# Layer norm of batch 0 and the first weight split placed among the heads of the self attention

## The diff under test

The first batch's norm leaves `norm_project` and goes into `attend`, for the self attention alone. A tile takes the heads from 20+5c on (c = 0 to 7): x and z are loaded two heads ahead, z is turned in head 20+5c, the statistics follow in the next head, offset, normalization, gain and shift in the heads up to the fourth, and x1 is turned and split in the fifth; so heads 25, 30, ... 55 turn a z and an x1. The turned tiles use the three banks of the score blocks. The query weights are loaded in heads 4 to 7 and split in heads 10 to 14. `norm_project` starts with `src[0]` and the first split weights in SBUF. Its other rows, from batch 1 on, are as before.

```diff
-def attend(nc, stage, causal, ident, tri, scr, z_t, den):
+def attend(nc, stage, causal, ident, tri, scr, z_t, den, norm=None):
+    BASE = {20 + 5 * c: c for c in range(NC)} if norm else {}
...
+        def beside(n, later):
+            return BASE.get(n - later)
...
+            yield "row", 0
+            for n in range(HEADS):
+                for k in range(NE):
+                    if k == FIRST and n + 1 < HEADS:
+                        yield "row", n + 1
+                    if k == FIRST and norm and n == 18:
+                        yield "den", 0
+                    if k == FIRST and beside(n, 0) is not None:
+                        yield "z", beside(n, 0)
+                    if k == FIRST and beside(n, 5) is not None:
+                        yield "x1", beside(n, 5)
+                    yield n, k
...                                              # SyncE, at the end of a head
+                if norm:
+                    norm_rows(n)                 # loads and stores of the tile, its weights
...                                              # TensorE, causal_head(n)
                 if n + 1 < HEADS:
                     turn_max(n + 1)
+                turn_norm(n)                     # den once, z (4 transposes), x1 (4 transposes)
                 max_tiles(n + 2, EARLY[0])
...                                              # ScalarE, ahead of exps(n, k)
+                    if norm:
+                        norm_ops(n, k)           # k = 2: abs, normalize, abs; k = FIRST: x1 hi
...                                              # GpSimd
+                if beside(n, 2) is not None:
+                    norm_offset(beside(n, 2))
+                if beside(n, 4) is not None:
+                    norm_gain(beside(n, 4))
                 if causal:
                     for i in TILES[0]:
                         cut(n, i)
                     add_pair(n, 0)
+                    if beside(n, 4) is not None:
+                        norm_shift(beside(n, 4))
                     for i in TILES[1]:
                         cut(n, i)
...                                              # VectorE
                 if n + 1 < HEADS:
                     max_rows(n + 1)
+                if norm:
+                    norm_early(n)                # reciprocals, z times 1/den, bn_stats, x1 lo
                 for group in EARLY:
                     reduce_tiles(n + 2, group)
+                if norm:
+                    norm_late(n)                 # weight split, masks, residual, bn_aggr
...                                              # norm_project, SyncE
             sp.dma_start(den_sb, den).then_inc(den_in, 16)
-            for c in range(2):
-                load_tile(0, c)
+            load_tile(1, 0)
+            sp.dma_start(sel_sb[:, :, :], sel).then_inc(consts_in, 16)
+            sp.dma_start(iota_sb[:, :], iota).then_inc(consts_in, 16)
+            load_w(0)
             sp.dma_start(g_sb[:, :], g_row.partition_broadcast(P)).then_inc(norm_in, 16)
             sp.dma_start(b_sb[:, :], b_row.partition_broadcast(P)).then_inc(norm_in, 16)
-            load_w(0)
-            for c in range(2, R):
-                load_tile(0, c)
...
+            load_keep(0, 0)
+            load_source(0, 0)
             load_tile(1, 1)
             load_keep(0, 1)
+            load_source(0, 1)
+            load_w(1)
...                                              # norm_project, TensorE
             turn_den()
-            pe.wait_ge(rden_done, 1)
-            for c in range(NC):
-                turn_z(0, c)
-                if c >= 4:
-                    turn_x1(0, c - 4)
             for b in range(B):
                 for j in range(STEPS):
                     step(b, j)
...                                              # norm_project, GpSimd
-            for c in range(NC):
-                offset(0, c)
-                if c:
-                    gain_shift(0, c - 1)
-            gain_shift(0, NC - 1)
             mask_source(0, 0)
             mask_source(0, 1)
```

More of the change, by code:

```diff
@@ L389, in attend @@
     E_BANKS = 3
-    READY = 3
+    READY = 5 if norm else 3
     EARLY = ((0, 1), (2, 3), (7,)) if causal else ((0,), (1,), (2,), (3,))
@@ L448, in attend @@
         tri_sb = s.sb("tri", [P, S]) if causal else None
+        if norm:
+            w_raw = s.sb("w_raw", [P, ND, D])
+            x = [s.sb(f"x{i}", [P, D]) for i in range(2)]
+            z = s.sb("z", [P, ND, P])
+            abs_out = s.sb("abs", [P, D])
+            g_sb, b_sb = s.sb("gain", [P, D]), s.sb("shift", [P, D])
+            abs_sum = [s.sb(f"abs_sum{i}", [P, 2]) for i in range(2)]
+            stats = [s.sb(f"stats{i}", [P, 6]) for i in range(2)]
+            mv = [s.sb(f"mv{i}", [P, 2]) for i in range(2)]
+            rs = [s.sb(f"rs{i}", [P, 4]) for i in range(2)]
+            neg_half, minus = s.sb("neg_half", [P, 1]), s.sb("minus", [P, 1])
+            den_sb = s.sb("den", [H, S])
+            rden = s.sb("rden", [P, NC, H])
         mx = [s.wide(f"mx{i}") for i in range(2)]
@@ L467, in attend @@
         z_out = [s.sem(f"z_out{i}") for i in range(2)]
+        if norm:
+            w_in, w_hi_done, w_lo_done = s.sem("w_in"), s.sem("w_hi_done"), s.sem("w_lo_done")
+            norm_in, x_in, z_in = s.sem("norm_in"), [s.sem(f"x_in{i}") for i in range(2)], s.sem("z_in")
+            den_in, den_turned, rden_done = s.sem("den_in"), s.sem("den_turned"), s.sem("rden_done")
+            abs_done, keep0_done = s.sem("abs_done"), s.sem("keep0_done")
+            abs1_done, keep1_done = s.sem("abs1_done"), s.sem("keep1_done")
+            z_turned, zn_done, y_done = s.sem("z_turned"), s.sem("zn_done"), s.sem("y_done")
+            stats_done, mv_done, ve_done = s.sem("stats_done"), s.sem("mv_done"), s.sem("ve_done")
+            rstd_done, negated, offset_done = s.sem("rstd_done"), s.sem("negated"), s.sem("offset_done")
+            xn_done, gained, x1_done = s.sem("xn_done"), s.sem("gained"), s.sem("x1_done")
+            x1_turned, x1t_hi, x1t_lo = s.sem("x1_turned"), s.sem("x1t_hi"), s.sem("x1t_lo")
+            x1_out, mask_out = [s.sem(f"x1_out{i}") for i in range(2)], s.sem("mask_out")
+        def beside(n, later):
+            return BASE.get(n - later)
         def mx_order():
@@ L490, in scores, with bank_order, bank_of @@
             return mx[buffer][:, at + a:at + z]
[L492 to L498, removed]
-        def turned(n):
[L502 to L509, removed]
+        def bank_order():
+            yield "row", 0
[10 more added lines that the diff above has]
+                    yield n, k
+        users = list(bank_order())
+        user_number = {user: i for i, user in enumerate(users)}
+        def bank_of(*user):
+            return et[user_number[user] % E_BANKS]
+        def turned(n):
+            return bank_of("row", n)[0:NC, 0:P]
         def weights(n, i, a, z):
@@ L546, in store, with load_tile, norm_rows @@
                 sp.dma_start(den[n, :].rearrange("(r x) -> r x", r=HPG), acc_sb[n % 2][0:P:DK, 2 * P:]).then_inc(z_out[n % 2], 16)
+            def load_tile(c):
+                if c >= 2:
+                    sp.wait_ge(x1_out[c % 2], 16 * (c // 2))
+                    sp.wait_ge(x1_turned, c - 1)
+                    sp.wait_ge(abs1_done, c - 1)
+                sp.dma_start(x[c % 2][:, :], norm.x_rows[0, c * P:(c + 1) * P, :]).then_inc(x_in[c % 2], 16)
+                wait(sp, y_done, c)
+                sp.dma_start(z[:, :, :], z_t[0, :, row_block(c, True)].rearrange("(g p) s -> p g s", p=P)).then_inc(z_in, 16)
+            def norm_rows(n):
+                if 4 <= n < 8:
+                    sp.dma_start(w_raw[:, n - 4, :], norm.wq[(n - 4) * P:(n - 3) * P, :]).then_inc(w_in, 16)
+                if n == 12:
+                    sp.dma_start(g_sb[:, :], norm.g_row.partition_broadcast(P)).then_inc(norm_in, 16)
+                if n == 14:
+                    sp.dma_start(b_sb[:, :], norm.b_row.partition_broadcast(P)).then_inc(norm_in, 16)
+                if n == 17:
+                    for i in range(2):
+                        sp.wait_ge(z_out[i], 16 * (HPG + 1) * H // 2)
+                    sp.dma_start(den_sb[:, :], den[0:H, :]).then_inc(den_in, 16)
+                if beside(n, -2) is not None:
+                    load_tile(beside(n, -2))
+                if beside(n, 6) is not None:
+                    c = beside(n, 6)
+                    sp.wait_ge(x1_done, c + 1)
+                    sp.dma_start(norm.x1_rows[0, c * P:(c + 1) * P, :], x[c % 2][:, :]).then_inc(x1_out[c % 2], 16)
+                if beside(n, 7) is not None:
+                    c = beside(n, 7)
+                    sp.wait_ge(keep1_done, c + 1)
+                    sp.dma_start(norm.key_mask[0, c * P:(c + 1) * P].unsqueeze(1), norm.keep1[:, c, :]).then_inc(mask_out, 16)
             for n in range(2):
@@ L567, in _ @@
                 sp.wait_ge(z_out[i], 16 * (HPG + 1) * HEADS // 2)
+                if norm:
```

(179 more changed lines are left out.)

151 lines of the change are left out of this document (59 added, 92 removed).

## What the kernel has to compute

```python
mask0 = 1.0 - jnp.all(x == 0, axis=2, keepdims=True)
z  = _mha(x, x, Wq1, Wk1, Wv1, mask0, causal=True)      # B=4, S=1024, D=512, 16 heads of 32
x1 = _layernorm(x + z, ln1_g, ln1_b)
mask1 = 1.0 - jnp.all(x1 == 0, axis=2, keepdims=True)
z  = _mha(x1, context, Wq2, Wk2, Wv2, mask1, causal=False)
x2 = _layernorm(x1 + z, ln2_g, ln2_b)
...                                                      # two dense layers, a last norm, a last attention
```

## Baseline

| | |
|---|---|
| time, median of three runs | 2983.76 us (2983.22 to 2984.87) |
| the profiled execution: own time, span | 2972.53 us, 2970.8 us |
| mean granted TensorE clock | 0.948 |
| busy TensorE / VectorE / ScalarE / GpSimd | 92% / 62% / 44% / 51% of the span |
| self attention, last TensorE instruction | starts at 885.57 us |
| second projections, first DMA issue | 892.60 us |
| one head of the self attention | about 8.38 us |
| granted clock, 400 to 800 us | 1.00 |
| granted clock, 890 to 940 us | 0.50 |
| TensorE busy, 890 to 960 us | 25.4 of 70 us |
| SyncE issuing in one head (600.33 to 608.57 us) | 7.7 us |
| 1,024 KB loads (weights, context), issue to landing, 890 to 990 us | 8.9 to 18.4 us |

### Its profile

One profiled execution on the slowest core, in us unless ns is written; L12 is line 12 of the kernel. 1 busy time (PEld: TensorE's weight loads), 2 busy tenths in 40 slices (PEclk: granted clock), 3 DMA queues, 4 the chain that ended last, 5 costly groups with the idle time before them and its releaser, 6 DMA issues. The chain is left out here.

```text
span 2970.8 us, 53510 instructions
## 1 busy us (share of the span) xinstructions
PE 2721.8 (92%) x20496; PEld 1998.9 (67%) x20496; DVE 1830.0 (62%) x3098; ACT 1305.4 (44%) x2497; POOL 1521.2 (51%) x1420
## 2 busy tenths in 40 slices
PE   7999699999983899969999999999986989799999
PEld 6888577777762677745665666666545767678777
DVE  5443477777755756437777777777738887453453
ACT  1122266666653334316666666666642333122222
POOL 0000388888874444308888888888873443000000
PEclk9999799999995999979999999999987989899999
DMA  6553444444437898622323222232314330412210
GB/s 240 215 214 143 116 131 127 123 130 131 128 84 184 205 218 233 209 95 72 87 73 86 74 80 80 73 87 73 85 48 130 100 96 36 156 36 100 100 36 36
DMA packets 215197, 346.98 MB, mean 117 GB/s; under 512 B 37760, under 2 KB 122368, under 8 KB 214944
## 3 DMA queue, kind: packets, MB, share of 16 engines
q1 hardware_dynamic: 214944, 343.56, 39.2%
HBM read 215.48 MB, written 126.89 MB: 115 GB/s over the span
## 5 line engine op out<-in xcount | busy, mean ns | idle before, releaser
L788 DVE TENSOR_REDUCE cross_shift<-cross_mx 128x1 f32<-128x1024 f32 x512 | 590.2, 1210 | 129.3 <-PE cross_mx L578 129.3
L718 ACT ACTIVATE cross_weights<-cross_et 128x512 f32<-128x512 f32 x1024 | 536.9, 600 | 215.9 <-PE cross_et L604 209.2
L757 POOL TENSOR_TENSOR cross_chain<-cross_chain,cross_weights 128x1024 f32<-128x1024 f32 x192 | 456.5, 2409 | 0.0
L784 DVE CUSTOM_DVE_ANT_0 self_mx<-self_mx,self_tri 128x128 f32<-128x128 f32 (+7 forms) x512 | 372.2, 781 | 62.8 <-PE self_mx L578 55.8
L578 PE MATMUL cross_mx<-cross_k_stack,cross_q_stack 97*128 97x512 f32 x1024 | 366.5, 440 | 21.4 <-DMA cross_k_stack<-len_mask 19.4
L757 POOL TENSOR_TENSOR cross_chain<-cross_weights 128x1024 f32<-128x1024 f32 x128 | 312.4, 2441 | 134.8 <-ACT cross_weights L718 134.8
L718 ACT ACTIVATE self_weights<-self_et 128x512 f32<-128x512 f32 x576 | 296.2, 607 | 176.6 <-PE self_et L604 176.3
L604 PE MATMUL cross_et<-cross_q_stack,cross_k_stack 99*128 99x512 f32 x1024 | 332.4, 405 | 0.9 <-ACT cross_weights L718 0.6
L747 POOL TENSOR_TENSOR self_pair<-self_weights 128x896 f32<-128x896 f32 (+3 forms) x256 | 329.2, 1307 | 0.0
L578 PEld LDWEIGHTS cross_mx<-cross_k_stack,cross_q_stack 97*128 97x128 f32 x1024 | 167.0, 193 | 130.3 <-DVE cross_shift L788 67.3
L621 PE MATMUL cross_acc<-cross_weights,cross_v 128*32 128x256 f32 x4096 | 250.7, 386 | 0.0
(11 more groups left out here) (242 smaller groups left out, 4847.1 us busy)
## 6 DMA issues: line engine op xcount, KB each, us to landing
self_k_stack<-k_split SPq DMA_DIRECT2D x192, 128.0 KB
self_q_stack<-q_split SPq DMA_DIRECT2D x192, 128.0 KB
cross_k_stack<-k_split SPq DMA_DIRECT2D x192, 128.0 KB
cross_q_stack<-q_split SPq DMA_DIRECT2D x192, 128.0 KB
proj_raw<-in_xt SPq DMA_DIRECT2D x16, 1024.0 KB, 8.3
v_heads<-proj_v_batch SPq DMA_DIRECT2D x8, 2048.0 KB, 8.7
q_split<-proj_stage0hi SPq DMA_DIRECT2D x16, 512.0 KB, 3.6
q_split<-proj_stage0lo SPq DMA_DIRECT2D x16, 512.0 KB, 5.2
```

The costliest lines, as they stand in the source:

```text
L718: act.activation(pt[n % 2][buffer][:, at:at + width], scored(n, k)[:, 0:width], ACT.Exp, scale=SCALE)\
L757: pool.tensor_tensor(chain[n % 2][c][:, :], so_far[:, :], pt[n % 2][i][:, :], ALU.add).then_inc(sum_done, 1)
L784: dve.tensor_tensor_reduce(out=scores(n, j, 0, end), in0=scores(n, j, 0, end), in1=tri_sb[:, S - end:S], scale=-1.0, scalar=3e38, op0=ALU.add,
L788: dve.tensor_reduce(out, scores(n, j, 0, S), AX.X, ALU.max, negate=True).then_inc(mx_read, 1)
```

## Measured

Run time went up by 1.4%.

The changed kernel takes 3022.81 us (median of 4 runs, 3012.84 to 3033.91) where the kernel before takes 2983.49 us (4 runs, 2975.65 to 2984.87): a ratio of 1.0139, 95% interval 1.0115 to 1.0162. It is slower by 1.4%. The profiled execution took 3022.86 us, its span is 3021.2 us, the mean granted clock 0.946.

What follows compares the result with a forecast made beforehand. It took the chain of norm steps to bound the second projections' start and TensorE the self attention: 2983.8 - 55 + 9 + 8 + 1 = 2946.8 us, predicted as 2946 us, range 2932 to 2962 us.

Steps and rivals of the forecast that it cites:

- The second projections start their third block 59 us earlier: Start of the second projections: projection follows the denominators at about 897.6 us, so step 1 opens near 907, 59 us earlier.
- 55 us are left after the masking of the context: Second projections, step 2: GpSimd masks both context halves before making the offset ScalarE's normalization awaits, leaving a 55 us gain.
- the second context half was counted as the eleventh load in the queue: Second projections: as eleventh load it was estimated to land near 914 us, be masked near 920 and normalized near 922.
- TensorE's inserted work costs 9 us: Self attention: 16 groups of four transposes at 0.60 us at most and the denominators cost TensorE full time, about 9 us.
- stalls behind VectorE and GpSimd another 8 us: Self attention: insertions on VectorE and GpSimd shift TensorE or delay pair sums by perhaps 0.5 us each, about 8 us together.
- GpSimd's 2.6 us of gain and shift: Self attention: in each of eight heads GpSimd takes this work, and its pair sums end late by perhaps 0.5 us.
- The 0.2 us a head that TensorE was said to wait for VectorE already: Self attention, kernel before: VectorE is 76% busy and TensorE waits for it in nearly every head, 0.2 us each.
- 1 us for more semaphores to clear: A term of the forecast: the change has more semaphores to clear, which costs 1 us.
- the sum: The forecast time for the whole kernel: 2983.8 - 55 + 9 + 8 + 1 = 2946.8 us.
- the way to the other side: Self attention: some 45 heads lose 1.5 us each through coupled score banks and nearly full issue queue, 2998 us; chance 0.04.

## Review

### Why the prediction was wrong

The main cause of the measured outcome: the store of the key mask, 128 rows of one 4-byte value, stands in SyncE's queue ahead of the k and q loads of a coming head, seven times in the self attention (an eighth comes after the last loads). The loads behind it are late, TensorE waits up to 7.9 us for them, and then works for some 8 us at a granted clock of 0.50. In the changed kernel seven places in the self attention lose 71 us so. The changed kernel's time was 1.0139 times that of the kernel before; with those stores made of 4 packets it was 0.9953 times, and with only the eight stores added to the kernel before, that one became 2.0% slower (62 us).

Point by point:

- *The second projections start their third block 59 us earlier, and 55 us are left after the masking of the context.* 61 us and 53 us by the timeline, 46.9 us by the end of the stage. The mechanism was right, GpSimd's masking included, though the second context half was counted as the eleventh load in the queue and is the fourteenth DMA there. In the traces of three variants of the changed kernel (small mask stores, mask stores behind the loads, small mask stores with x and z loaded apart) the same stage was 57 to 65 us shorter than before, so the 8 us that are missing are no fixed cost of the change; what makes the stage differ from trace to trace was not tried.
- *TensorE's inserted work costs 9 us and stalls behind VectorE and GpSimd another 8 us.* This term was mis-sized by 11 us at most: with small mask stores and x and z loaded apart, the self attention ended 28.1 us later than before, where 17 us were forecast, and some 6 us of the 28.1 lie in heads behind the loads. Heads with eight transposes took 10.53 us (2.15 over 8.38, where 1.2 of transposes and about 0.5 of stall were forecast), the statistics 0.53 us each (forecast 0.5), the weight split about 4.5 us over five heads. GpSimd's 2.6 us of gain and shift, which were to cost 0.5 us a time, cost nothing that shows: TensorE waited 0.7 us in all for its pair sums, in that kernel between 500 and 940 us. The 0.2 us a head that TensorE was said to wait for VectorE already were a misreading: the row is one of weight loads (PEld), which run beside the matmuls, and in the trace before TensorE's matmuls waited for VectorE 0.2 us in all between 400 and 880 us.
- *1 us for more semaphores to clear.* From the last copy to the next stage's first issue it was 1.4 us more than before.
- *Failed step: the sum has no term for the transfers.* The prediction gave the inserted DMAs no term, and named the nearly full issue queue only in the way to the other side. It never asked how long each inserted DMA holds up what stands behind it in the queue, the heads' own loads. The missing terms are 71 us of the mask stores' places and 4.1 us in the one head behind x and z loads that comes before any mask store. In the 71 us some 18 us of the other x and z loads are hidden: with the mask stores made small, seven heads lost 21.5 us behind those loads, that first one included, and with x loaded one head earlier 6 us.
- *The way to the other side*, some 45 heads losing 1.5 us each, 2998 us, had a chance of 0.04. The loss was of that size (68 us forecast for this way, 71 us measured in the seven places) but of another kind: seven places with 10 us each, all at a wait for the k rows, where some 45 heads with 1.5 us each were thought of. That the sizes agree is chance.

The numbers to see it were there before the change. A head's k, q and v loads are issued at 600.33 to 604.5 us of the trace before, and the next head's first scores start at 606.64 us, so there are a few microseconds to spare, not more. And the kernel before does the same mask stores in its second projections, where its view of the transfers has them at 12.5 us from issue to landing, for half a KB, against 2.0 us for stores of 256 KB in its dense layers. That is a hint and no proof, as the transfers are fuller there (DMA share 0.75 from 890 to 990 us):

```profile
x_rows<-mlp_x SPq DMA_DIRECT2D x32, 256.0 KB, 2.0
...
key_mask<-all_keep SPq DMA_DIRECT2D x32, 0.5 KB, 12.5
```

The store's own packets do not show the cost. In the trace of the changed kernel they take about 0.01 us each by their records; the 124 packets of 2 to 8 KB that start in the 9.4 us behind them take up to 1.2 us each. Behind a store of 4 packets, load packets take at most 0.2 us each.

The Trainium skill, DMA: Bandwidth & Descriptors, section "Specifications", says that for a transfer under 512 bytes the DMA engine reads, modifies and writes; its section "Queues, rings and completion order" says that each DMA engine takes the descriptors of a ring in their order. The runs agree with the second: with each mask store issued behind the k, q and v loads, TensorE's wait for the k rows fell from 50.3 to 6.7 us, a wait of 18.5 us came up for the rows of maxima, which are now issued behind the store, and the ratio fell from 1.0139 to 1.0048. For the first, packets of 4 and of 128 bytes are both under 512 bytes, and only the store of 4-byte packets is felt. Whether their number or their size does it, and why the load packets behind them take so long, no run here shows.

The clock's part is read from rows: TensorE stood still from about 594.8 to 601.55 us, the granted clock fell from 1.00 to 0.50 at about 599 us and was back at about 609 us, and the place cost 10.6 us for 6.80 us of wait. Some 8 us of work at half the clock account for about 4 us, by estimate, and 3.8 are to be explained. The Trainium skill, TensorE: Matmul & The Clock Gate, part 1, says that the array runs at half rate after it has been idle, until activity releases it; the trace agrees (0.50 from 600 to 608 us).

### What to carry to other kernels

Work that is moved into a stage brings its DMAs along, and for each of them two things are to be asked: how long it holds up the queue (its bytes do not tell: 512 bytes cost about 10 us as 128 packets and nothing that shows as 4), and what the stage itself has in the queue behind it and how many microseconds early that is. In this kernel a stage whose TensorE is 99.9% busy had loads that arrived only a few microseconds early. A store of one value per partition is better sent out in few packets, or where nothing waits behind it; issuing it behind the most urgent loads brought the ratio to the kernel before from 1.0139 to 1.0048, few packets brought it to 0.9953. Where loads of some hundred KB have to be inserted into such a stage, try to spread them over several heads: here the trace shows the gain (21.5 us of lost time down to 6 us), while the intervals of the measured times overlap.

### What the runs showed that was not expected

- A store of 512 bytes in 128 packets of 4 bytes was followed by 9.4 us in which the 16 transfer engines were 99% busy and moved 54 GB/s, and cost about 10 us of a kernel that was waiting behind it; the same bytes in 4 packets cost nothing that shows. The time is recorded on the load packets behind the store, not on its own.
- A wait of 6.8 us of TensorE cost 10.6 us, with the granted clock at 0.50 for about 8 us after it.
- With small mask stores, 512 KB of loads ahead of the heads' own cost up to 5.4 us a time in a stage whose DMA share was 0.47 on the mean (500 to 880 us), 256 KB at a time at most 1.4 us.
